# A transformer layer on one core: shared expert by two token tiles with stationary weights, router logits by four tiles, and a semaphore step for each bank of maxima

## The chip, the core and the metric

The kernel runs on one core of one Trainium2 chip, as one launch. The metric is the device time of that launch in microseconds (us). A core has TensorE (PE in the profile; its weight loads are listed apart as PEld), VectorE (DVE), ScalarE (ACT), GpSimd (POOL) and SyncE (SP, which here only issues DMAs). PSUM, where matmuls write, has eight banks of 512 fp32 columns.

## What is computed

The input is 8192 tokens (4 sequences of 2048) of width 512. The layer is post-norm: attention, residual, layernorm, then a mixture of experts, residual, layernorm. In short:

```python
q = rope(x @ Wq.T)            # 16 heads of 32
k, v = rope(x @ Wk.T), x @ Wv.T   # one head of 32, shared by all
attn = softmax(causal(q @ k.T * 32**-0.5)) @ v
x = layernorm(x + attn @ Wo.T)
scores = softmax(x @ gate_w)                      # 8 experts
sel = top_k(scores + expert_bias, 2)
for each token and chosen expert e, with s = scores[e]:
    h = silu(s*x @ w1[e]) * (s*x @ w3[e]);  routed += h @ w2[e]
out = silu(x @ sw1) * (x @ sw3) @ sw2 + routed    # sw: shared expert, width 448
x = layernorm(x + out)
```

## The kernel before, in words

A tile is 128 tokens; there are 64. Five programs follow each other, each a block with one instruction stream per engine, joined by semaphores.

**Projections** make q, k and v. **Attention** walks over 544 periods, one for each pair of a query tile and a key tile at or below the diagonal. In a period PE writes four banks of scores (`scores`, L559; two PSUM banks in turn), ACT turns them into probabilities, PE multiplies them by v (`values`, L602) and sums them (`sum_up`, L614). The softmax needs each row's maximum ahead of its scores, so PE also computes scores the other way round into four PSUM banks (`maxima`, L586) and DVE takes the largest of each bank (`largest`, L709, four reads for a unit of maxima). There are 544 units; a table made at build time hands one or two of them to each period, and the first few run ahead of the first scores. The four matmuls of a unit have 32 rows of contraction each, in four different row groups of the array. PE waits once for a unit, until DVE has read all four banks of the unit before, and DVE waits once, until the whole unit is written. Those on the diagonal add a mask matmul for each bank (L592).

**After attention** (`post_attention`), for each tile PE multiplies by Wo (`project`, L800, plain fp32: eight records of 512 columns), DVE adds the residual and normalises (L861 to L872), PE transposes the result (`turn_x1`, L808), ACT copies the transposition to SBUF and PE multiplies it by gate_w (`gate`, L815, output 128 x 8), which DVE stores (L877). The order of PE is project(t), gate(t-2), turn_x1(t-1); the output bank of project is free once DVE's addition L861 has read it.

**Routing** turns the logits into lists. **The experts** are three stages: a shared stage e5 for the first 20 tiles, the routed experts e6 for 136 tiles of gathered tokens, and a late shared stage e7 for the other 44 tiles. Matmuls of experts run in the type fp32r with each operand split in a rounded part and a rest; a product is three passes (high x high, high x rest, rest x high). For each tile of a shared stage PE transposes x (L1351, four), runs `up` (L1360, 24 matmuls with x stationary and 448 columns of weights moving), `down` of the tile before (L1378, 12 matmuls of 512 columns, the 448 rows cut in four of 112), and transposes the gated h (L1368, four). ACT and DVE split x and h in their parts in between. In e5 POOL scatters the lists with 128 indirect DMAs while PE works; e6 begins when the list has been read back (L1340) and e5's last results are stored. In e7 DVE also does 64 jobs, one per token tile (44 of its own, 20 kept from e5): add the routed rows (L1467), statistics (L1470, L1472), and a layernorm (L1487). `moments` and `normalise` of tiles k-1 and k-2 stand in DVE's order behind the work for tile k.

Weights of an expert are copied by SP into one of three slots of `wbuf` with two DMAs (L1078, L1297, L1564), in e6 from addresses held in registers, when the table says that a new expert begins. SP issues them ahead of the store of the same step.

```python
if m >= 1:
    pe.wait_ge(s_read, MBANKS * (m - 1) + banks[-1] + 1)
```

is the wait of a unit of maxima; `s_read` counts DVE's reads, `s_mx` the units that are written.

Of the kernel before, what the change touches and what calls it, by code (L numbers as in the profile page):

```python
# [5 lines left out]
def build(nc, B, T, HID, H, F, NE, TOPK,  # L6
# [32 lines left out]
    FP = F // KC  # L39
    W3, W2, WW = KC * F, 2 * KC * F, 2 * KC * F + KC * HID  # L40
# [272 lines left out]
    def attention():  # L313
# [106 lines left out]
        with ExitStack() as st:  # L420
# [34 lines left out]
            MX = 1  # L455
# [88 lines left out]
            def _(pe):  # L544
# [26 lines left out]
                def maxima(m, banks):  # L571
# [8 lines left out]
                    if m >= 1:  # L580
                        pe.wait_ge(s_read, MBANKS * (m - 1) + banks[-1] + 1)
                    diag = k + w == tile(g) * P + P
                    for i in range(n):
                        for j in banks:
                            rows = slice(j * D, (j + 1) * D)
                            mm = nc.tensor.matmul(psum[:, max_bank(j), i * w:(i + 1) * w], qm[r][rows, h + i, cols],  # L586
                                                  km[batch(g) % 2][rows, k:k + w],
                                                  start=(i == 0 or not diag), stop=not diag)
                    if diag:
                        for j in banks:  # L590
                            o = psum[:, max_bank(j), :].rearrange("p (i w) -> p i w", w=w)
                            mm = nc.tensor.matmul(o[:, :, w - P:w], identb[:, :], mask_q[:, 0:n, :],  # L592
                                                  start=False, stop=True)
                    mm.then_inc(s_mx, 1)
# [147 lines left out]
    def post_attention():  # L742
        with ExitStack() as st:
            wo = sb(st, "wo", [P, HG, HID])
            gw = sb(st, "gw", [P, KC, NE])
            at = sb(st, "at3", [P, 2, HG, P])
            xs = sb(st, "xs3", [P, 2, HID])
            xt = sb(st, "xt3", [P, 2, KC, P])
# [11 lines left out]
                                           sem(st, "s3_gc"))  # L760
            s_ln, s_var, s_std = sem(st, "s3_ln"), sem(st, "s3_var"), sem(st, "s3_std")
# [4 lines left out]
            def _(sp):  # L766
# [4 lines left out]
                sp.dma_start(gw[:, :, :], gate_w.rearrange("(c p) n -> p c n", p=P)).then_inc(s_w, 16)  # L771
# [23 lines left out]
            def _(pe):  # L795
# [15 lines left out]
                def gate(t, r):  # L811
                    pe.wait_ge(s_xc, t + 2)
                    pe.wait_ge(s_gc, t + 1)
# [7 lines left out]
                project(0, 0, 0)  # L821
                project(1, 0, 1)
                turn_x1(0, 0)
                with pe.Fori(1, NT // 2) as i:
                    for r in range(2):
                        t = 2 * i + r
                        project(t, i, r)
# [832 lines left out]
```

## Time and profile before

| | us |
|---|---|
| median of 3 runs (4713.98 to 4715.75) | 4714.29 |
| the profiled execution | 4711.46 |
| its span, first to last instruction | 4709.7 |

| stretch of the span | what runs | length, us |
|---|---|---|
| 25 to 281 | projections | 256 |
| 302 to 2491 | attention | 2189 |
| 2507 to 2817 | after attention | 310 |
| 2817 to 2863 | routing | 46 |
| 2863 to 3042 | e5, PE's part (POOL's to 3052) | 179 |
| 3064 to 4313 | e6 | 1249 |
| 4319 to 4709.7 | e7 | 391 |

Busy times overlap: a matmul's record spans its whole passage through the array, while the next one starts before it ends. So the distance from start to start tells what a matmul costs in a dense stream, not its record's length. "xN" is a number of records merged in one row, and the time beside it runs from the first start to the last end. In brackets stands the idle time ahead of a row and what ended it.

### The profile page before, as it was taken

To read this page: it belongs to the slowest core of one execution; us is meant where nothing else is said; L and a number is where in the kernel's file an instruction comes from. 1 tells how busy PE (TensorE), PEld (TensorE's weight loads), DVE (VectorE), ACT (ScalarE), POOL (GpSimd) and SP (SyncE) were. 2 spreads that over 40 slices of the span, in tenths; PEclk is the share of its full clock that TensorE was granted. 3 is DMA by queue.
4 is the path that set the end of the run, shared out by engine and by line. 5 is a ranking of instruction groups with operands and counts; after the bars stand their busy time and mean duration, and the time that the engine had idled before them with its cause. 6 is when DMAs were issued, how large, how long until landed. Compare 5 with 4: busy or idle time off the path is not lost. (4 is left out here: it accounts for less than half of the span.)

```text
span 4709.7 us, 74380 instructions
## 1 busy us (share of the span) xinstructions
PE 4355.7 (92%) x25547; PEld 2606.1 (55%) x25637; DVE 2587.5 (55%) x4264; ACT 1950.9 (41%) x3508; POOL 1944.6 (41%) x1367
## 2 busy tenths in 40 slices
PE   7958889999999999999998996899999999988999
PEld 6732223333333333333334555788888888877888
DVE  5437777788777878688753554222222222212777
ACT  2215456566665666566662111122222222222554
POOL 0015557667675677667671004611111111111555
PEclk9969899999999999999999998999999999999999
DMA  6742213242224322222114444221114111144555
GB/s 209 220 148 75 61 57 89 66 110 82 73 65 102 92 68 86 71 80 78 47 59 134 167 164 170 56 103 58 58 60 157 59 58 58 59 155 163 178 183 169
DMA packets 237609, 488.31 MB, mean 104 GB/s; under 512 B 27901, under 2 KB 97406, under 8 KB 233934
## 3 DMA queue, kind: packets, MB, share of 16 engines
q1 hardware_dynamic: 187698, 323.44, 19.5%
q0 software_dynamic: 49696, 161.96, 13.1%
q8 instruction: 140, 2.29, 0.2%
q14 instruction: 75, 0.61, 0.0%
HBM read 303.60 MB, written 181.18 MB: 103 GB/s over the span
## 5 line engine op out<-in xcount | busy, mean ns | idle before, releaser
L709 DVE TENSOR_REDUCE mparts<-psum 128x1 f32<-128x512 f32 (+2 forms) x2176 | 1348.2, 682 | 477.5 <-PE psum L586 281.7
L466 POOL TENSOR_TENSOR both<-probs 128x1024 f32<-128x1024 f32 x512 | 1218.9, 2402 | 739.5 <-ACT probs L658 738.5
L658 ACT ACTIVATE probs<-psum 128x512 f32<-128x512 f32 x2176 | 1188.4, 595 | 784.6 <-PE psum L559 590.7
L559 PE MATMUL psum<-qs,ks 97*128 97x512 f32 x2176 | 874.5, 474 | 16.0 <-DMA qs<-mrow 8.9
L559 PEld LDWEIGHTS psum<-qs,ks 97*128 97x128 f32 x2176 | 352.0, 193 | 706.9 <-ACT probs L658 570.0
L923 PE MATMUL psum<-wbuf,e_xh 128*128 x2176 | 642.3, 376 | 41.5 <-issue 40.0
L602 PE MATMUL psum<-probs,vs 128*32 128x512 f32 x4352 | 601.6, 626 | 1.8 <-ACT o_t L673 1.6
L1002 DVE SCALAR_TENSOR_TENSOR e_h<-psum,rlist,e_g 128x448 f32<-128x448 f32 x136 | 93.0, 684 | 678.8 <-ACT e_g L964 678.8
L923 PEld LDWEIGHTS psum<-wbuf,e_xh 128*128 128x128 f32 x2176 | 406.5, 191 | 101.1 <-issue 65.5
L1542 POOL COPY idx<-rlist 128x1 int32 x136 | 25.1, 184 | 957.9 <-PE psum L914 954.0
L586 PE MATMUL psum<-km,qm 32*128 32x512 f32 (+2 forms) x2816 | 288.3, 437 | 131.0 <-DVE mparts L709 110.1
L923 PE MATMUL psum<-wbuf,e_xl 128*128 x1088 | 402.9, 370 | 0.0
L964 ACT ACTIVATE e_g<-psum,rlist 128x448 f32<-128x448 f32 x136 | 86.5, 636 | 668.9 <-PE psum L923 668.9
L938 PE MATMUL psum<-wbuf,e_hh 112*128 x1088 | 353.0, 406 | 1.5 <-DVE e_hl L1013 1.5
L614 PE MATMUL psum<-both,ones 128*32 128x256 f32 x4096 | 335.3, 400 | 1.3 <-POOL both L466 1.3
L586 PEld LDWEIGHTS psum<-km,qm 32*128 32x128 f32 x2816 | 126.0, 188 | 320.2 <-DVE mparts L709 231.8
L1360 PE MATMUL psum<-wbuf,e_xh 128*128 128x448 f32 x1024 | 299.1, 374 | 2.8 <-DVE e_xl L1440 2.8
L720 DVE RECIPROCAL rden<-rden 128x128 f32<-128x128 f32 x256 | 240.0, 940 | 59.7 <-ACT rden L679 59.7
L1013 DVE TENSOR_TENSOR e_hl<-psum,e_hh 112x512 fp32r<-112x512 f32 x136 | 94.1, 692 | 299.4 <-ACT e_hh L973 299.4
L800 PE MATMUL psum<-wo,at 128*128 128x512 f32 x512 | 232.7, 597 | 17.0 <-DMA xs<-in_x 15.8
L923 PEld LDWEIGHTS psum<-wbuf,e_xl 128*128 128x128 f32 x1088 | 207.1, 190 | 17.0
L938 PEld LDWEIGHTS psum<-wbuf,e_hh 112*128 112x128 f32 x1088 | 194.4, 189 | 39.0 <-issue 1.8
(183 smaller groups left out, 5297.7 us busy)
## 6 DMA issues: line engine op xcount, KB each, us to landing
wbuf<-w_dram SPq DMA_DIRECT2D x20, 2816.0 KB, 13.8
qs<-q_dram POOLq DMA_DIRECT2D x96, 512.0 KB, 7.0
r_dram<-y SPq DMA_DIRECT2D x136, 256.0 KB, 2.0
raw<-in_w_all SPq DMA_DIRECT2D x64, 396.0 KB, 4.1
w_dram<-whi SPq DMA_DIRECT2D x64, 396.0 KB, 2.4
w_dram<-wlo SPq DMA_DIRECT2D x64, 396.0 KB, 3.2
xt<-in_x_t POOLq DMA_DIRECT2D x16, 1024.0 KB, 8.6
q_dram<-qhi SPq DMA_DIRECT2D x64, 256.0 KB, 2.9
```

Of the source, the lines that this page charges most:

```text
L466: pool.tensor_tensor(both[:, k % 2, u:u + 2, :], probs[:, a % RING, u:u + 2, :], probs[:, b % RING, u:u + 2, :], ALU.add).then_inc(s_both, 1)
L559: mm = nc.tensor.matmul(o, ks[batch(g) % 2][:, j * P:(j + 1) * P], qs[r][:, u * HG:(u + 1) * HG, column(g):column(g) + P], start=True, sto ...
L586: mm = nc.tensor.matmul(psum[:, max_bank(j), i * w:(i + 1) * w], qm[r][rows, h + i, cols], km[batch(g) % 2][rows, k:k + w], start=(i == 0 ...
L602: mm = nc.tensor.matmul(psum[u * D:(u + 1) * D, OUT, :], vs[batch(g) % 2][:, j, :], probs[:, p % RING, u, :], start=(j == 0), stop=(j == t ...
L614: mm = nc.tensor.matmul(psum[u * D:(u + 1) * D, DEN, col:col + width], ones[:, :], src[:, u, col:col + width], start=begin, stop=(end and ...
L658: nc.scalar.activation(probs[:, p % RING, u, :], psum[:, score_bank(n), :], ACT.Exp, scale=SCALE).then_inc(s_ex, 1)
L709: nc.vector.reduce_max(mparts[:, g % MB, j, h:h + n, c], psum[:, max_bank(j), :].rearrange("p (h w) -> p h w", w=w), axis=AX.X).then_inc(s ...
L720: nc.vector.reciprocal(r, r).then_inc(s_rden, 1)
L800: mm = nc.tensor.matmul(psum[:, 1, :], at[:, r, k, :], wo[:, k, :], start=(k == 0), stop=(k == HG - 1))
L923: mm = nc.tensor.matmul(psum[:, bank, 0:F], a[:, k, :], w(P, part, col + k * F, F), start=(k == 0 and n == 0), stop=(k == KC - 1 and n == 2))
L938: mm = nc.tensor.matmul(psum[:, YB, :], a[:, k, :], w(FP, part, W2 + k * HID, HID), start=(k == 0 and n == 0), stop=(k == KC - 1 and n == 2))
L1360: mm = nc.tensor.matmul(psum[:, bank, 0:F], a[:, c, :], weights(P, part, col + c * F, F), start=(c == 0 and m == 0), stop=(c == KC - 1 and ...
```

## The change

- In `maxima` each matmul waits for DVE's read of its own bank, and each bank signals on its own (`MX = MBANKS`); `largest` waits for the bank it reads.
- In `post_attention` the transposed x of four tiles is gathered in `xt` (columns of 512). `gate` runs for four tiles at once: chunk k of the contraction goes to column tile k of the array (output partitions 32k to 32k+31), so four matmuls of 512 columns leave four partial sums. DVE copies them (`take_parts`, 128 x 512), `pick` adds the four parts with a matrix of ones and turns them, and DVE stores 128 x 32 logits. The loop body is eight tiles long: gate after tiles 2 and 6, pick after 0 and 4; the other four have neither.
- Weights w2 are cut in blocks of 128 rows, the last one of 64 rows held twice (rows 64 to 127 repeat it). Copying an expert takes 18 DMAs in place of 2 (`expert_weights`), with the same number of bytes. In `down` the last block needs two passes, its stationary operand holding the rounded part above and the rest below: 11 matmuls for a tile, not 12. This holds for e6 too, where ACT and DVE split h in two instructions each.
- The shared stages take two tiles at a time (`expert_core`). In `up` the weights are stationary (128 columns) and x moves (256 columns): three full blocks of w1 and of w3, and a block with 64 columns of each (`w_both`), 84 matmuls for two tiles, whose output is h already transposed, so L1368's transpositions go. `down` is done a group later, with h stationary.
- e5 takes 24 tiles (`EARLY`), e7 40. e5 loads x six tiles ahead, not four. In e7 the jobs of a group are done two groups later, between DVE's steps on h.

```diff
-                    if m >= 1:
-                        pe.wait_ge(s_read, MBANKS * (m - 1) + banks[-1] + 1)
                     for i in range(n):
                         for j in banks:
+                            if i == 0 and m >= 1:
+                                pe.wait_ge(s_read, MBANKS * (m - 1) + j + 1)
...
+                            if i == n - 1 and not diag:
+                                mm.then_inc(s_mx, 1)
...
-                        dve.wait_ge(s_mx, m + 1)
+                        dve.wait_ge(s_mx, MBANKS * m + j + 1)
...
+                def gate(g, slot):
+                    pe.wait_ge(s_xc, 4 * g + 5)
+                    pe.wait_ge(s_part, g + 1)
                     for k in range(KC):
-                        mm = nc.tensor.matmul(psum[:, 3, 0:NE], xt[:, r, k, :], gw[:, k, :],
-                                              start=(k == 0), stop=(k == KC - 1))
+                        mm = nc.tensor.matmul(psum[k * D:(k + 1) * D, 3, :], gw[:, k, :], xt[:, slot, k, :],
+                                              start=True, stop=True)
...
+                def pick(g):
+                    pe.wait_ge(s_part, g + 2)
+                    pe.wait_ge(s_gc, g + 1)
+                    for m in range(4):
+                        mm = nc.tensor.matmul(psum[:, 4, m * NE:(m + 1) * NE], parts[:, m * P:(m + 1) * P], pick_sum[:, :],
+                                              start=True, stop=True)
...
+                def tiles(i, first):
+                    for j in range(8):
+                        project(8 * i + j, 4 * i + j // 2, j % 2)
+                        if not (first and j == 0):
+                            turn_x1(8 * i + j - 1, (j + 1) % 2)
+                        if j == 2 and not first:
+                            gate(2 * i - 1, 1)
...
+    def expert_weights(eng, wbuf, w_dram, dst, src, s):
+        for part in range(2):
+            eng.dma_start(wbuf[:, ds(dst + part * WW, W2)].bitcast(f32), w_dram[part, :, ds(src, W2)]).then_inc(s, 16)
+            pieces = [(b, 0, b * P) for b in range(KC)]
+            pieces.append((KC - 1, P // 2, (KC - 1) * P))
+            for b, p, f in pieces:
+                end = f + (P if b < KC - 1 else P // 2)
+                while f < end:
+                    c, q = f // FP, f % FP
+                    n = min(end - f, FP - q)
+                    eng.dma_start(wbuf[p:p + n, ds(dst + part * WW + W2 + b * HID, HID)].bitcast(f32),
+                                  w_dram[part, q:q + n, ds(src + W2 + c * HID, HID)]).then_inc(s, 16)
+                    f, p = f + n, p + n
...
+        def up(pe, n, w):
+            pe.wait_ge(s["xlo"], GT * n + GT)
+            for b in range(KC):
+                pe.wait_ge(s["h"], KC * n + b + 1)
+                for m in range(2 if b < LAST else 1):
+                    for c in range(KC):
+                        for i, (x, part) in enumerate(((xh, 0), (xh, 1), (xl, 0))):
+                            lhs = w(slice(0, P), part, m * W3 + c * F + b * P, P) if b < LAST else w_both[:, part, c, :]
+                            mm = nc.tensor.matmul(psum[:, b, m * GW:(m + 1) * GW], lhs, x[:, c, :],
+                                                  start=(c == 0 and i == 0), stop=(c == KC - 1 and i == 2))
+                mm.then_inc(s["up"], 1)
...
+                        for g in range(NG_):
+                            up(pe, g, w)
+                            if g + 1 < NG_:
+                                turn(g + 1)
+                            if g >= 1:
+                                down(pe, g - 1, (g - 1) % 2, w)
+                        down(pe, NG_ - 1, (NG_ - 1) % 2, w)
...
+                            todo = [(k, q) for k in group(g - 2) for q in range(begins[k], ends[k])] if late and g >= 2 else []
+                            for b in range(KC):
+                                gated(dve, g, b)
+                                for k, q in todo[len(todo) * b // (KC - 1):len(todo) * (b + 1) // (KC - 1)] if b < KC - 1 else []:
+                                    moments_of(k, q)
+                                rest_h(dve, g, g % 2, b)
...
                         if late:
-                            normalise(n - 2)
-                            moments(n - 1)
-                            normalise(n - 1)
+                            for k in range(n - 2 * GT, n):
+                                for q in range(begins[k], ends[k]):
+                                    moments_of(k, q)
+                                normalise(k)
```

PE in the middle of attention, the second half of a period, before (`qs,ks` are the operands of scores, `probs,vs` of values, `km,qm` of maxima, `both,ones` of the sums; `s2_read` counts DVE's reads of maxima, `s2_ex` ACT's exponentials):

```order
2274 L559 MATMUL psum<-qs,ks 128x512 [waits s2_ex] x2
2275 L586 MATMUL psum<-km,qm 128x512 [waits s2_read]
2276 L586 MATMUL psum<-km,qm 128x512 x3
2277 L614 MATMUL psum<-both,ones 32x256 [waits s2_both]
2278 L614 MATMUL psum<-both,ones 32x256 x3
```

and with the change:

```order
2077 L562 MATMUL psum<-qs,ks 128x512 [waits s2_ex] x2
2078 L590 MATMUL psum<-km,qm 128x512 [waits s2_read] x4
2079 L619 MATMUL psum<-both,ones 32x256 [waits s2_both]
2080 L619 MATMUL psum<-both,ones 32x256 x3
2081 L562 MATMUL psum<-qs,ks 128x512 [waits s2_ex] x2
```

Nothing has moved here; the one wait of the unit has become one on each of its four matmuls.

DVE in e7, one tile, before (`e_h` is the gated h, `e_hl` its rest, `e_xl` the rest of x, `e_y` the rows that are normalised, `e_o` the result):

```order
1457 L1436 TENSOR_TENSOR e_h<-psum,e_g 128x448 [waits e7_silu]
1458 L1440 TENSOR_TENSOR e_xl<-psum,e_xh 128x512 [waits e7_xhi]
1459 L1456 TENSOR_TENSOR e_y<-psum,e_xin 128x512 [waits e7_o,e7_dn]
1460 L1446 TENSOR_TENSOR e_hl<-psum,e_hh 112x512 [waits e7_hhi]
1461 L1481 RECIPROCAL e_rstd<-e_std 128x2 [waits e7_std]
1462 L1487 TENSOR_SCALAR e_o<-e_y,e_mv,e_rstd 128x512 [waits e7_st2,e7_rstd]
1463 L1487 TENSOR_SCALAR e_o<-e_y,e_mv,e_rstd 128x512 [waits e7_st0]
1464 L1467 TENSOR_TENSOR e_y<-e_y,e_g 128x512 [waits e7_gs,e7_y]
```

and with the change, the end of the last group:

```order
1640 L1045 TENSOR_TENSOR e_hl<-e_h,e_hh 128x256 [waits e7_hhi]
1641 L1040 TENSOR_TENSOR e_h<-psum,e_g 64x256 [waits e7_hlo,e7_silu]
1642 L1048 TENSOR_TENSOR e_hh<-e_h,e_hh 64x256 [waits e7_hhi]
1643 L1606 RECIPROCAL e_rstd<-e_std 128x2 [waits e7_std]
1644 L1612 TENSOR_SCALAR e_o<-e_y,e_mv,e_rstd 128x512 [waits e7_st0,e7_rstd]
1645 L1612 TENSOR_SCALAR e_o<-e_y,e_mv,e_rstd 128x512 [waits e7_st1]
1646 L1606 RECIPROCAL e_rstd<-e_std 128x1 [waits e7_std]
1647 L1612 TENSOR_SCALAR e_o<-e_y,e_mv,e_rstd 128x512 [waits e7_st2,e7_rstd]
1648 L1580 TENSOR_TENSOR e_y<-psum,wbuf 128x512 [waits e7_o,e7_dn] x4
1649 L1590 TENSOR_TENSOR e_y<-e_y,e_gs 128x512 [waits e7_gs,e7_y]
```

The jobs of the last four tiles (from row 1649 on, seven in all) now stand behind the last additions, which wait for the last down.

## Rows read from the trace of the kernel before

**Rows 1.** The page: busy time, share of the span and instructions of each engine.
```profile
PE 4355.7 (92%) x25547; PEld 2606.1 (55%) x25637; DVE 2587.5 (55%) x4264; ACT 1950.9 (41%) x3508; POOL 1944.6 (41%) x1367
```

**Rows 2.** The late stage by window: us, PE, PEld, DVE, ACT, POOL busy, PEclk, DMA share, GB/s.
```profile
4340.00:4709.70 369.70, 359.12 (x1857) 318.43 (x1856) 265.37 (x514) 184.12 (x253) 197.55 (x184) 0.99 0.55 175
```

**Rows 3.** PE's waits from 300 to 2500: us in total, times, longest us.
```profile
PE psum L586 <- DVE mparts L709: 110.1, 68, 4.1
```

**Rows 4.** Timeline in attention: start us, us, engine, line, operation [idle before <-releaser].
```profile
1506.11 0.51 PE L586 MATMUL psum<-km,qm 32*128 32x512 f32 x4 [1.50 <-DVE mparts L709]
1506.54 0.16 PEld L614 LDWEIGHTS psum<-both,ones 128*32 128x32 f32 x8 [0.25 <-issue]
```

**Rows 5.** Timeline ahead of the first scores: masks of a unit.
```profile
325.16 1.48 PE L592 MATMUL psum<-mask_q,identb 128*128 128x512 bf16 x3 [0.33 <-issue]
```

**Rows 6.** Timeline of one token tile after attention.
```profile
2702.32 3.60 PE L800 MATMUL psum<-wo,at 128*128 128x512 f32 x8
...
2705.76 0.95 PE L815 MATMUL psum<-gw,xt 128*128 128x8 f32 x8
...
2705.96 0.69 DVE L861 TENSOR_TENSOR y<-psum,xs 128x512 f32<-128x512 f32 x1 [1.59 <-PE psum L800]
...
2706.57 0.63 PE L808 MATMUL psum<-ident,x 128*128 128x128 f32 x4
...
2707.04 3.17 PE L800 MATMUL psum<-wo,at 128*128 128x512 f32 x7
```

**Rows 7.** Timeline of PE, one tile of the shared expert.
```profile
2960.42 0.71 PE L1378 MATMUL psum<-wbuf,e_hh 112*128 112x512 f32 x2
...
2963.25 0.60 PE L1368 MATMUL psum<-ident,e_h 128*112 128x128 f32 x4
2963.61 0.64 PE L1360 MATMUL psum<-wbuf,e_xh 128*128 128x448 f32 x2
...
2968.55 0.60 PE L1351 MATMUL psum<-ident,e_xin 128*128 128x128 f32 x4
...
2972.10 0.64 PE L1360 MATMUL psum<-wbuf,e_xh 128*128 128x448 f32 x2
```

**Rows 8.** Timeline at the start of an up step: weight loads (PEld), a matmul.
```profile
3031.48 0.30 PEld L1360 LDWEIGHTS psum<-wbuf,e_xh 128*128 128x128 f32 x2
...
3031.79 0.19 PEld L1360 LDWEIGHTS psum<-wbuf,e_xl 128*128 128x128 f32 x1
3031.98 0.36 PE L1360 MATMUL psum<-wbuf,e_xl 128*128 128x448 f32 x1
```

**Rows 9.** Timeline of the early stage: its first up, and the handover.
```profile
2865.79 1.11 PE L1360 MATMUL psum<-wbuf,e_xh 128*128 128x448 f32 x2 [1.41 <-DVE e_xl L1440]
...
3056.72 0.19 POOL L1542 COPY idx<-rlist 128x1 int32 x1 [3.94 <-ACTq L1529]
...
3063.80 1.11 PE L923 MATMUL psum<-wbuf,e_xh 128*128 x2 [1.49 <-DVE e_xl L1007]
```

**Rows 10.** Timeline of the late stage: first up, its end, last down matmul.
```profile
4321.76 1.11 PE L1360 MATMUL psum<-wbuf,e_xh 128*128 128x448 f32 x2 [1.41 <-DVE e_xl L1440]
...
4329.28 0.60 PE L1351 MATMUL psum<-ident,e_xin 128*128 128x128 f32 x4
...
4700.14 0.39 PE L1378 MATMUL psum<-wbuf,e_hl 112*128 112x512 f32 x1
```

**Rows 11.** Timeline of DVE behind the last down: two jobs in a row.
```profile
4701.95 0.69 DVE L1467 TENSOR_TENSOR e_y<-e_y,e_g 128x512 f32<-128x512 f32 x1
...
4703.61 0.69 DVE L1467 TENSOR_TENSOR e_y<-e_y,e_g 128x512 f32<-128x512 f32 x1
```

**Rows 12.** Groups by line: half-and-high passes of down, routed experts.
```profile
L938 PE MATMUL psum<-wbuf,e_hh 112*128 x1088 | 353.0, 406 | 1.5 <-DVE e_hl L1013 1.5
```

**Rows 13.** Weight DMAs of the routed experts: who waited (us, times), landing.
```profile
  PE psum L923: 20.1, 3
...
DMA to landing us min/median/max: 9.1/13.8/18.4
```

More of the change, by code:

```diff
@@ L817, in gate @@
                     mm.then_inc(s_g, 1)
-                pe.wait_ge(s_w, 80)
[L821 to L827, printed above, removed]
-                        gate(t - 2, r)
-                        turn_x1(t - 1, 1 - r)
-                gate(NT - 2, 0)
+                def pick(g):
[4 more added lines that the diff above has]
+                                              start=True, stop=True)
+                    mm.then_inc(s_pk, 1)
@@ new lines, in tiles @@
+                def tiles(i, first):
[5 more added lines that the diff above has]
+                            gate(2 * i - 1, 1)
+                        if j == 4 and not first:
+                            pick(2 * i - 1)
+                        if j == 6:
+                            gate(2 * i, 0)
+                        if j == 0 and not first:
+                            pick(2 * i - 2)
@@ L831, in _, with copy_x1 @@
+                pe.wait_ge(s_w, 80)
+                pe.wait_ge(s_init, 5)
+                tiles(0, True)
+                with pe.Fori(1, NT // 8) as i:
+                    tiles(i, False)
                 turn_x1(NT - 1, 1)
-                gate(NT - 1, 1)
+                pick(NT // 4 - 2)
+                gate(NT // 4 - 1, 1)
+                pick(NT // 4 - 1)
             @block.scalar
             def _(act):
-                def copy_x1(t, r):
+                def copy_x1(t, slot, m):
@@ L846, in _, with tiles @@
                 act.sem_inc(s_xc, 1)
-                root(0, 0)
-                root(1, 1)
-                copy_x1(0, 0)
-                with act.Fori(1, NT // 2) as i:
-                    for r in range(2):
-                        root(2 * i + r, r)
-                        copy_x1(2 * i + r - 1, 1 - r)
-                copy_x1(NT - 1, 1)
+                def tiles(i, first):
+                    for j in range(8):
+                        root(8 * i + j, j % 2)
+                        if not (first and j == 0):
+                            copy_x1(8 * i + j - 1, (j - 1) % 8 // 4, (j - 1) % 4)
+                tiles(0, True)
+                with act.Fori(1, NT // 8) as i:
+                    tiles(i, False)
+                copy_x1(NT - 1, 1, 3)
             @block.vector
@@ L1383, in _, with w @@
-                        pe.wait_ge(s_wl, 320 if late else 32)
-                        turn_x(0)
-                        up(0)
-                        turn_x(1)
-                        turn_h(0)
-                        for k in range(1, n):
-                            up(k)
-                            if k + 1 < n:
-                                turn_x(k + 1)
-                            down(k - 1)
-                            turn_h(k)
-                        down(n - 1)
+                        def w(rows, part, col, width):
+                            return wbuf[rows, part * WW + col:part * WW + col + width]
@@ new lines, in _ @@
+                        for t in range(GT):
+                            split_x(act, 0, t)
+                        for g in range(NG_):
+                            for b in range(KC):
+                                silu(act, g, b)
+                                split_h(act, g, g % 2, b)
+                            if g + 1 < NG_:
+                                for t in range(GT):
+                                    split_x(act, g + 1, t)
+                            if late and g >= 2:
+                                for k in group(g - 2):
+                                    root(k)
```

428 lines of the change are left out of this document (234 added, 194 removed).

## The prediction

> **What bounds the kernel now.** I read the page first: PE is busy 92% of the span, the others 55% or less [rows 1]. Then the windows, stage by stage: only in the late shared stage e7 does a second engine come near, DVE with 265.4 of 369.7 us, 72% [rows 2]. Then the waits: in attention PE waits for DVE's reads of maxima 68 times, 110.1 us in all [rows 3]. Then timelines of one tile in each stage, for start-to-start distances, because records of matmuls overlap. So the terms are PE's matmuls in a dense stream, and at the seams what PE waits for. The sum is made against the profiled execution (4711.5); the median of the runs shown is 2.8 above it. A change under 0.2% (9 us) could hardly be told from none.
>
> **Maxima.** The four matmuls of a blocked unit take 0.43 us to the next matmul [rows 4]: they run in four row groups and overlap. The unit wait ends when DVE has read the fourth bank. With a wait for each bank, three matmuls go during that wait, but the fourth still needs the fourth read, so the wait itself stays. What is left behind it is one matmul, about 0.23 (a 512-column matmul in a stream, below), not 0.43: 0.2 a time, 68 times, **-13**. On the units with masks ahead of the first scores DVE read only after all four masks, 0.43 apart [rows 5]; now it starts after the first. Four such units, two with masks of 512 columns (1.3 each) and two of 256 (0.6), of which the wider half lies ahead of the first scores: **-4**. Where PE isn't blocked I take nothing: the waits are already met and are part of the matmuls. Bounds: 0 (the wait only changes hands) and the whole -110. I stay near the lower one, since in the case shown DVE goes straight to other work and has no bubble to lose. The Trainium skill ("TensorE: Matmul & The Clock Gate", The cost: per-tile semaphore tail) speaks against this part: increments of concurrent tiles are said to serialise, some 26 ns for each. Three more for each of 544 units would be an estimate of 43 us the other way, if PE had to stand for them.
>
> **After attention.** A tile takes 4.72 us (2702.32 to 2707.04), of which project 3.44 (2702.32 to 2705.76), gate 0.81 and turn_x1 0.47 [rows 6]. In four of eight tiles gate goes. But project needs the bank that DVE's addition frees: its read starts at 2705.96 and takes 0.69, so 0.89 us of the 1.28 can't be saved, plus some 0.03 of semaphore. The wait that replaces gate costs 0.92-0.47 = 0.45, and a tile without gate saves 0.36: 32 x 0.36 = 11.5. The other half holds a pick, also eight records of a full weight load with 8 columns (0.81), or a gate of eight records of 512 columns in four column tiles, about 1.0 by the eight records of values in attention: 0.15 more, 16 times, 2.4. At the end pick, gate, DVE's copy and pick stand in a chain, +2. Sum **-7**.
>
> **Routed experts.** One of twelve down matmuls goes. Twelve take 2.83 (2960.42 to 2963.25), 0.227 each in the stream [rows 7]; 136 tiles by the count of records (1088 of the high passes, 8 a tile) [rows 12]: **-31**. ACT and DVE each get an instruction more for h, hidden by the next up (4.9 us). The weights now come by 18 DMAs. SP's issues (0.35 each and registers, some 8 us) end before its next store is due, a tile being 9 us. PE stood 20.1 us in three waits for such weights, and the last of a pair lands 18.4 us after its issue [rows 13], so bytes, not issues, set it; I take 2 us more for each of three or four: **+7** (0 to +30: all issue time added).
>
> **Shared stages.** A pair of tiles takes 16.98 now (2 x 8.49, 2963.61 to 2972.10) [rows 7]: up 4.94, x turned 0.35, down 2.83, h turned 0.36 each. New, for the pair: x turned 0.79, down 22 x 0.227 + 0.1 = 5.1, h turned 0. Up has 84 matmuls of 256 columns instead of 48 of 448, the same columns, but 36 more starts and loads. This distance decides the case. 448 columns take 0.2035 (0.61 for three), 512 take 0.2275. Scaled with the same 0.0165 on top, 256 take 0.123; on the line through both points, 0.131. The other question is whether a 128-column load keeps up. Its record is 0.19 long, but of two loads in 0.30 the second starts 0.11 after the first [rows 8], and eight full loads with 8-column matmuls passed in 0.81, 0.10 each [rows 6]. So a load holds the path for 0.11 and hides under 0.107 of columns, just. Bounds 0.11 and 0.203 (the load's record and the same rest: in the stream a load starts at 3031.79 and its matmul at 3031.98). I take 0.123, the load rows being nearest. Up is then 84 x 0.123 + 0.07 = 10.4, the pair 16.3: -0.7. Against it stands the same page of the skill (What overlaps and what doesn't): a weight load overlaps running matmuls only if its row group differs. By that the distance would be the sum of both. The rows disagree: at 448 columns 0.2035 is less than 0.187 of columns and 0.11 of load.
>
> *Late stage:* from first up to the end of last down 378.8 now (4321.76 to 4700.5) [rows 10]. New: 20 x 16.3 - 0.8, the slow first matmuls 2.6 (first up 7.52 against 4.94), 0.7 for the second tile's x, and 2.9 between the first two ups, where h and x are split with no down to hide it: 331.3, **-47.5**. DVE: 6.1 us a tile x 2, more jobs in each tile (64 in 40, not 44) and eight half-width steps make some 14 of 16.3, with waits for ACT's root behind. One group in five has four jobs, and there x's rest comes about 1 us late: **+5**. Behind the last down the seven jobs of four tiles now run alone, 1.66 each [rows 11] + 0.53 of layernorm, 0.64 a tile of root: 18, with addition and store 21.4 against 9.2: **+12**.
>
> *Early stage:* before, PE was done ahead of POOL's lists; 7.1 us lay between the index copy and the first routed up [rows 9]. Now 24 tiles: from 2865.8, 12 x 16.3 - 0.8 + 6.2 = 3066.8, addition and store 4.4, then 8.1: 3079.3 against 3063.8, **+15.5**. PE's cover of POOL is gone, and PE is what is late next. Sum of the shared stages -15.
>
> **Sum:** -17 -7 -31 +7 -15 = -63, so 4648.5 for the profiled execution, 4651 as a median.
>
> **Rivals.** *(1) Loads don't hide under 256 columns.* Distance 0.203: 84 x 32 = 2688 matmuls x 0.08 = +215, **4866**. It decides from 0.147 on, where the gain is used up. For it: load records of 0.19, and no fp32r stream of under 448 columns over all rows in the trace. Against it: the 0.10 and 0.11 above. 12%.
> *(2) Waits break up the four row groups.* If a matmul with a wait of its own starts only after the one before, a unit costs 0.91 in place of 0.43, +0.48 x 544 = +261, without the gain: **4929**. It decides from 0.15 a unit. For it: no row-tiled matmul with a wait of its own is in the trace. 5%.
> *(3) Increments cost PE.* Mechanism: each bank's signal delays the matmul behind. Were it a tenth of the distance between scores, 0.08 a unit, +44: **4695**. That is the skill's tail rule above, by rows only an assumption. 8%.
> *(4) DVE becomes the bound in e7.* Its jobs between the steps on h hold back x's rest each group, by 2 us: 20 x 2 = +40: **4691**. For it: 14 of 16.3 plus waits. 10%.
> *(5) The waits for maxima half vanish,* since DVE starts each unit sooner and falls behind less: -55 for -13: **4609**. 5%.
>
> **How the numbers follow.** The forecast holds 60%. Its own spread is 4605 to 4690 (the up distance by 0.008 each way is 22 us, weights +23, maxima +-13). The range takes in (3), (4), (5) and leaves out (1) and (2): 4600 to 4740. Faster by over 0.2% are the forecast, (3) to (5), less a few per cent where terms pile up: 0.78; slower (1) and (2): 0.17; same 0.05.
>
> **What would show it.** Distance of up matmuls 0.12 to 0.13, a pair in 16.3; about 0.92 between project's last slot and the next project where there is no gate; in maxima the waits for DVE near 100 us still, but one matmul behind them; a routed tile 0.23 shorter; e6's first up near 3055 (the gains before it taken off), 21 us behind the last down. An up distance above 0.147, or units of maxima over 0.6 us, would make it wrong.

## The result and the profile after

The changed kernel takes 4725.9 us (median of 12 runs, 4716.9 to 4731.2) where the kernel before takes 4711.0 (12 runs, 4697.9 to 4716.4). The ratio is 1.0034 [1.0025, 1.0044]: slower by 15 us, where the prediction had 63 us less. The profiled span is 4719.8 against 4709.7. Of the runs below, one execution of waits_only took 9190.6 us, about twice the others, which no trace explains; the times and ratios leave it out.

I divide both traces at the same places, PE's first matmul or transpose of each stage, and compare the lengths (us, worked out from the starts in the timelines of PE). "X turned" and "h turned" are the transpositions of x and of h.

| stretch | before | after | difference | forecast |
|---|---|---|---|---|
| start to first maxima | 302.1 | 303.5 | +1.4 | |
| attention, to its last matmul | 2188.2 | 2176.8 | -11.4 | -17 |
| from there to routing's matmul | 345.3 | 345.8 | +0.5 | -7 |
| routing, to e5's first x turned | 27.7 | 27.9 | +0.2 | |
| e5, to e6's first x turned | 197.9 | 207.7 | +9.8 | +15.5 |
| e6, to e7's first x turned | 1258.1 | 1271.9 | +13.8 | -24 |
| e7, to the end of the span | 390.4 | 386.3 | -4.2 | -30.5 |

Two stages hold most of the miss: e6 with 38 us and e7 with 26. The page still shows PE busy for 93%:

```profile
PE 4372.4 (93%) x26076; PEld 2577.1 (55%) x26077; DVE 2665.0 (56%) x4493; ACT 1924.7 (41%) x3720; POOL 1947.2 (41%) x1367
```

**PE's waits**, whole kernel after (us in total, times, longest us):

```profile
PE psum L1087 <- issue: 67.1, 81, 12.8
PE psum L996 <- DVE e_xl L1030: 27.5, 21, 3.1
...
PE psum L590 <- DVE mparts L714: 19.2, 24, 2.3
```

L1087 is up in e6; before, the same row had 40.0 us. L996 is up in the shared stages. L590 answers to [rows 3] and fell from 110.1 to 19.2 us, though attention is only 11.4 us shorter.

**A routed tile**, timeline of PE after: last part of down, h turned, next up, in the two tiles of one loop pass.

```profile
3503.44 0.60 PE L1095 MATMUL psum<-ident,e_h 128*128 128x128 f32 x4
3504.55 0.67 PE L1087 MATMUL psum<-wbuf,e_xh 128*128 x2 [0.51 <-issue]
...
3512.09 0.62 PE L1104 MATMUL psum<-wbuf,e_hh 128*128 x2
3512.56 0.60 PE L1095 MATMUL psum<-ident,e_h 128*128 128x128 f32 x4
3513.25 0.67 PE L1087 MATMUL psum<-wbuf,e_xh 128*128 x2
...
3522.32 0.67 PE L1087 MATMUL psum<-wbuf,e_xh 128*128 x2 [0.48 <-issue]
```

Down does have eleven matmuls. But h turned, worth 0.36 us in a stream, takes 1.11 and 0.69 to the next up. Before, the same two stood at 0.89 and 0.50:

```profile
3503.68 0.60 PE L930 MATMUL psum<-ident,e_h 128*112 128x128 f32 x4
3504.57 0.68 PE L923 MATMUL psum<-wbuf,e_xh 128*128 x2 [0.29 <-issue]
...
3512.79 0.60 PE L930 MATMUL psum<-ident,e_h 128*112 128x128 f32 x4
3513.29 0.67 PE L923 MATMUL psum<-wbuf,e_xh 128*128 x2
...
3522.41 0.67 PE L923 MATMUL psum<-wbuf,e_xh 128*128 x2 [0.28 <-issue]
```

The pair of tiles goes from 17.84 us to 17.77, not to 17.38. What down gave back, the gap took. The up of a tile begins at a fixed distance from something that is not down. DVE's timelines show from what, here for the first of these tiles, after and then before:

```profile
3501.53 0.68 DVE L1169 SCALAR_TENSOR_TENSOR e_h<-psum,rlist,e_g 128x448 f32<-128x448 f32 x1 [4.50 <-ACT e_g L1130]
```

```profile
3501.55 0.68 DVE L1002 SCALAR_TENSOR_TENSOR e_h<-psum,rlist,e_g 128x448 f32<-128x448 f32 x1 [4.53 <-ACT e_g L964]
```

From the end of this row, when h is there, to the next up it is 2.34 us in both kernels. Over 900 us of e6 the median is 2.33 us in one tile of two and 1.92 to 1.94 in the other, before as after, while the time from h to h turned fell from some 1.4 us to 1.2, by the saved matmul.

**The weights' DMAs**, SP's queue after at an expert of one tile:

```profile
4227.10 0.36 SPq L950 DMA_DIRECT2D wbuf<-w_dram  x1
4227.68 4.49 SPq L958 DMA_DIRECT2D wbuf<-w_dram  x8
4232.37 0.42 SPq L950 DMA_DIRECT2D wbuf<-w_dram  x1
4233.00 4.58 SPq L958 DMA_DIRECT2D wbuf<-w_dram  x8
```

The issues run from 4227.10 to 4237.6, 10.5 us. PE's waits for the pieces (who waited for L958: us, times; [rows 13] had 20.1 in 3):

```profile
  PE psum L1087: 33.0, 4
```

**The late shared stage**, timeline of PE after: x turned, down of the group before, then the next up, in a group of four jobs.

```profile
4445.95 1.04 PE L984 MATMUL psum<-ident,wbuf 128*128 128x128 f32 x8
4446.74 0.70 PE L1009 MATMUL psum<-wbuf,e_hh 128*128 128x512 f32 x2
...
4455.09 0.80 PE L996 MATMUL psum<-e_xh,wbuf 128*128 128x256 f32 x2 [3.09 <-DVE e_xl L1030]
```

The distances the prediction disputed came out as it said. Up takes 10.17 us (4435.77 to 4445.95), 0.121 a matmul; x turned 0.79; down 5.1; together 16.05 against a forecast of 16.3. What was missing is the wait behind it: 0.5 to 0.7 us ahead of most ups, and 3.0 to 3.1 four times, three of them in a group with four jobs (in the fourth, from 4633, DVE had first stood for a store of the output, and began the group late). After such a wait the up itself is often slow: the one from 4455.09 takes 12.81 us to the next x turned, not 10.17. DVE in that group:

```profile
4446.29 0.67 DVE L1590 TENSOR_TENSOR e_y<-e_y,e_gs 128x512 f32<-128x512 f32 x1
...
4447.94 2.10 DVE L1590 TENSOR_TENSOR e_y<-e_y,e_gs 128x512 f32<-128x512 f32 x1
...
4451.56 0.41 DVE L1040 TENSOR_TENSOR e_h<-psum,e_g 64x256 f32<-64x256 f32 x1
4452.44 1.27 DVE L1048 TENSOR_TENSOR e_hh<-e_h,e_hh 64x256 fp32r<-64x256 f32 x1 [0.48 <-ACT e_hh L1026]
4453.74 1.29 DVE L1030 TENSOR_TENSOR e_xl<-psum,e_xh 128x512 fp32r<-128x512 f32 x2
```

L1590 begins a job: there are two in the last step. h's last step (L1040, L1048) stands behind them, and the rest of the next x (L1030), for which PE waits, behind h's last step. Two of these rows are also longer than usual, the second L1590 with 2.10 us for 0.68 and L1048 with 1.27 for 0.42, and both stand beside an addition of POOL. No run parts this from the number of jobs.

**After attention**, timeline of PE, a tile with gate and one without ([rows 6] had 4.72 us):

```profile
2603.18 3.70 PE L810 MATMUL psum<-wo,at 128*128 128x512 f32 x8 [0.35 <-DVE y L891]
2606.72 0.60 PE L818 MATMUL psum<-ident,x 128*128 128x128 f32 x4
2607.25 1.06 PE L826 MATMUL psum<-xt,gw 128*32 128x512 f32 x8
2608.25 3.70 PE L810 MATMUL psum<-wo,at 128*128 128x512 f32 x8
2611.78 0.60 PE L818 MATMUL psum<-ident,x 128*128 128x128 f32 x4
2612.73 3.70 PE L810 MATMUL psum<-wo,at 128*128 128x512 f32 x8 [0.34 <-DVE y L891]
```

A tile with gate takes 5.07 us, one without 4.48, one with pick 4.79 (2612.73 to 2617.52). Eight tiles hold two, four and two of these: 37.64 us against 8 x 4.71 before. The saving and its price are equal.

### The profile page after: what moved, and what is told of

It is laid out like the page before. It is cut to its first block and busy times, and to the rows that moved or that the text cites. A ratio compares the mean times of both kernels' runs of the same rounds, so it can differ in the third digit from the quotient of the medians.

```text
span 4719.8 us, 76344 instructions
## 1 busy us (share of the span) xinstructions
PE 4372.4 (93%) x26076; PEld 2577.1 (55%) x26077; DVE 2665.0 (56%) x4493; ACT 1924.7 (41%) x3720; POOL 1947.2 (41%) x1367
## 5 line engine op out<-in xcount | busy, mean ns | idle before, releaser
L1087 PE MATMUL psum<-wbuf,e_xh 128*128 x2176 | 641.7, 376 | 76.4 <-issue 67.1
L1087 PEld LDWEIGHTS psum<-wbuf,e_xh 128*128 128x128 f32 x2176 | 406.6, 190 | 143.8 <-issue 111.7
L590 PE MATMUL psum<-km,qm 32*128 32x512 f32 (+2 forms) x2816 | 357.6, 439 | 49.6 <-POOL ones L478 20.8
L1087 PE MATMUL psum<-wbuf,e_xl 128*128 x1088 | 402.5, 370 | 0.0
L1104 PE MATMUL psum<-wbuf,e_hh 128*128 x1088 | 354.3, 407 | 5.3 <-DVE e_hh L1183 5.3
L996 PE MATMUL psum<-e_xh,wbuf 128*128 128x256 f32 x1536 | 289.3, 290 | 27.5 <-DVE e_xl L1030 27.5
L590 PEld LDWEIGHTS psum<-km,qm 32*128 32x128 f32 x2816 | 154.7, 189 | 275.6 <-DVE mparts L714 174.0
L996 PEld LDWEIGHTS psum<-e_xh,wbuf 128*128 128x128 f32 x1536 | 248.1, 198 | 36.8 <-DVE e_xl L1030 35.9
L1180 DVE TENSOR_TENSOR e_hl<-psum,e_hh 128x384 fp32r<-128x384 f32 x136 | 75.8, 558 | 288.0 <-ACT e_hh L1141 288.0
L996 PE MATMUL psum<-e_xl,wbuf 128*128 128x256 f32 x768 | 221.6, 288 | 0.0
```

The lines of the kernel that those rows point to most:

```text
L996: mm = nc.tensor.matmul(psum[:, b, m * GW:(m + 1) * GW], lhs, x[:, c, :], start=(c == 0 and i == 0), stop=(c == KC - 1 and i == 2))
L1087: mm = nc.tensor.matmul(psum[:, bank, 0:F], a[:, k, :], w(P, part, col + k * F, F), start=(k == 0 and n == 0), stop=(k == KC - 1 and n == 2))
L1104: mm = nc.tensor.matmul(psum[:, YB, :], a, w(rows, part, W2 + k * HID, HID), start=(n == 0), stop=(n == len(passes) - 1))
```

## Experiments

All were timed in five rounds against the kernel before, whose median was 4708 to 4709 us in each of the three sets. A ratio is to that. "Less than the changed kernel" is a difference of medians from different sets; the kernel before had 4711.0 in the changed kernel's, 2 to 3 us more. By the ratios the differences are 14 us for two_loads (17 by medians), 65 for early_regs (71), 27 for rotate_only (27), 85 for regs_loads (87) and 12 for e7_jobs (13). early_regs and regs_loads have 4 timed executions each, before_early_regs and combined 5, combined_x 6, the others 11 or 12. The times of one stage come from single traces; in attention alone, kernels with the same code there differed by up to 13 us between traces (2170.5 to 2183.9), so what attention is worth is read from the ratios.

### The parts alone: max_only and gate_only

max_only is the kernel before with the new attention code:

```
-                    if m >= 1:
-                        pe.wait_ge(s_read, MBANKS * (m - 1) + banks[-1] + 1)
...
+                            if i == 0 and m >= 1:
+                                pe.wait_ge(s_read, MBANKS * (m - 1) + j + 1)
...
+                            if i == n - 1 and not diag:
+                                mm.then_inc(s_mx, 1)
```

> The kernel before with the waits and increments for each bank of maxima alone. Theory A: this part gives what the end of attention shows in the trace after, some 11 us (the last product of values is 11.4 us nearer to the first score): 4700 against 4711 of the kernel before. Theory B: the prediction's 17 us (4694), and the rest of it is lost where the gate's stage begins. Theory C: the increments cost what the waits give, 4711 within 0.1%.

Measured: 4700.6 us, 0.9981 [0.9971, 0.9992]. That is 8 us less (4 to 14 by the interval): A's 11 lies inside, B's 17 and C's nothing do not.

gate_only is the kernel before with the new `post_attention`.

> The kernel before with the new stage after attention alone. The trace after shows that stage in 311 us against 310 before. Theory A: the gate's matmuls stood beside work that PE has to wait for anyway (DVE's addition frees the bank of the next projection), so 0 to +2 us. Theory B: the prediction's -7 us holds, and the stage looked longer after only because its first loads came late (17.8 us of waits for them): -5 to -8.

Measured: 4711.8 us, 1.0009 [1.0000, 1.0017]: 3 us more (0 to 8 by the interval), near theory A. The prediction's -7 is excluded.

### Fewer transfers: two_loads

The host lays out w2 in 128-row blocks, so the piecewise loads go:

```
+        for b in range(KC - 1):
+            down[:, b] = w2[b * P:(b + 1) * P]
+        down[0:P // 2, KC - 1] = down[P // 2:P, KC - 1] = w2[(KC - 1) * P:]
...
-    LW = 16 * 18
+    LW = 16 * 2
```

> The changed kernel with w2 laid out in 128-row blocks, the last 64 rows twice, already in the input, so that an expert's weights come by 2 transfers again and not 18. Theory A: the 18 issues of some 0.55 us each stand one behind the other and put off the weights of the last one-tile experts; a cycle of 20 us goes back to 17: 11 to 16 us less than the changed kernel, with the three long waits ahead of the first up of an expert near 9, 5 and 5 us again. Theory B: the bytes set it and the waits come from elsewhere: 0 to 3 us less.

Measured: 4709.0 us, 1.0004 [0.9994, 1.0014], 17 us less than the changed kernel. PE's waits at the three one-tile experts, timeline of two_loads:

```profile
4226.98 1.11 PE L1077 MATMUL psum<-wbuf,e_xh 128*128 x2 [9.47 <-issue]
...
4243.72 1.11 PE L1077 MATMUL psum<-wbuf,e_xh 128*128 x2 [6.85 <-issue]
...
4260.81 1.11 PE L1077 MATMUL psum<-wbuf,e_xh 128*128 x2 [7.05 <-issue]
```

and after:

```profile
4227.85 1.11 PE L1087 MATMUL psum<-wbuf,e_xh 128*128 x2 [12.85 <-issue]
...
4247.85 1.11 PE L1087 MATMUL psum<-wbuf,e_xh 128*128 x2 [9.33 <-issue]
...
4268.24 1.11 PE L1087 MATMUL psum<-wbuf,e_xh 128*128 x2 [9.51 <-issue]
```

A cycle of 20 us went back to 17. Theory A holds: the issues count. The waits did not fall quite to the old 9, 5 and 5: the tile itself is shorter, so PE comes sooner and waits the difference. In the traces e6, to the start of the last row of down, takes 1251.7 us before, 1265.3 after and 1248.4 here. So with the extra DMAs out of the picture the eleventh-for-twelfth matmul is worth 3 us in e6, not 31.

### Where the saved matmul went: early_regs, rotate_only, before_early_regs

In up, PE loads two registers from a table (what to wait for, and where the weights are). They stood in its stream behind turn_h's wait for h. early_regs turns the loop by one step and loads them ahead of that wait:

```
-                    up(t)
+                    w = weights_of(pe, t, True)
+                    turn_h(t - 1)
+                    up(t, *w)
                     turn_x(t + 1, i + 1, r)
                     down(t - 1, weights_of(pe, t - 1, False))
-                    turn_h(t)
```

The wait for the weights themselves stays at the start of up.

> The changed kernel, but in the routed stage PE loads the registers with the place of the next tile's weights ahead of its wait for h, not behind turn_h. Theory A: the gap ahead of a routed up (0.3 us in one tile of two, 0.5 in the other, grown by as much as the saved down matmul was worth) is PE's sequencer, which begins these register loads only when h is there: the gap goes, the pair of tiles takes 17.3 us or less in place of 17.8, and the kernel 30 to 50 us less. Theory B: the gap is the branch of the loop or the fetch of instructions, and stays: within 5 us of the changed kernel.

Measured: 4654.5 us, 0.9895 [0.9878, 0.9911], 71 us less than the changed kernel and more than expected. The gap is gone:

```profile
3503.86 0.62 PE L1104 MATMUL psum<-wbuf,e_hh 128*128 x2
3504.32 0.60 PE L1095 MATMUL psum<-ident,e_h 128*128 128x128 f32 x4
3504.68 0.66 PE L1087 MATMUL psum<-wbuf,e_xh 128*128 x2
```

h turned takes 0.36 us to the next up, in both tiles. A tile takes 8.33 us and a pair 16.67, where the changed kernel's pair has 17.77. From h to up it is now 1.53 us.

rotate_only separates the two things that early_regs did. It has the turned loop, but `w = weights_of(pe, t, True)` behind `turn_h(t - 1)`.

> The changed kernel with the routed loop turned as in early_regs (turn_h, up, x turned, down), but with the register loads behind turn_h's wait for h, where the changed kernel has them. It parts early_regs' gain of 71 us in two: the loads' place, and the branch of the loop, which stood between turn_h and up in one of two tiles. Theory A (loads): both tiles of a pair keep a gap of 0.3 us ahead of up, 8.7 us each; the 0.4 us more of the branch tile goes: 25 to 30 us less than the changed kernel, 4697 to 4701. Theory B (branch): tiles of 8.35 us, all of early_regs' gain, 4655. Theory C: the branch tile keeps its 9.1: no change, 4726.

Measured: 4698.5 us, 0.9976 [0.9960, 0.9992], 27 us less than the changed kernel: theory A. Timeline of rotate_only:

```profile
3513.27 0.60 PE L1095 MATMUL psum<-ident,e_h 128*128 128x128 f32 x4
3513.93 0.67 PE L1087 MATMUL psum<-wbuf,e_xh 128*128 x2
```

In the medians 0.71 and 0.73 us here in the two tiles of a pair, and 1.92 from h to up in both: the 0.4 us that one tile of two had on top went with the branch. So the 71 us part into some 27 for the loop's branch between turn_h and up, and some 44 (0.32 a tile) for register loads behind the wait for h. The length of e6 in the traces, free of what attention scatters, says about the same: 1271.9 us in the changed kernel, 1242.2 in rotate_only, 1194.0 in early_regs, so 30 and 48 us.

> The kernel before, with the registers of the next tile's weights loaded ahead of the wait for h. Theory A (the sequencer starts the register loads only when h is there): the gaps ahead of up go here too, a tile takes up 4.98 + x turned 0.36 + twelve downs 2.87 + h turned 0.36 = 8.57 us in place of 8.92, so 48 us less over 136 tiles: 4663. That makes the gap common to both kernels, and the eleventh-for-twelfth matmul worth 0.23 a tile only where it is gone. Theory B (the new down order or the new weights made the gap): within 10 us of the kernel before.

Measured: 4658.0 us, 0.9895 [0.9881, 0.9909], 51 us less than the kernel before (a tile takes 8.58 us: 3507.79 to 3516.37). The loop is turned here as well, so this is the branch and the loads together. Theory A: the bound was in both kernels. With it removed, e6 takes 1200.9 us with twelve matmuls. regs_loads, which adds the two transfers to early_regs, takes 1172.2 there with eleven: 28.7 us less, near the prediction's 31 at last.

> The changed kernel with both: registers early, and an expert's weights in 2 transfers. If the two causes are separate, their gains add: 71 + 17 us less than the changed kernel's 4726, so near 4638. If the waits for the weights only fill time that the registers had hidden, or the other way round, 4645 to 4660.

Measured: 4638.9 us, 0.9854 [0.9839, 0.9869], 87 us less than the changed kernel where the sum was 88 (by the ratios 85 and 79). Within the noise the gains add, so the two causes are separate.

### The late shared stage: e7_jobs, combined, combined_x

e7_jobs places DVE's jobs otherwise in the last stage:

```
+                                for k, q in todo[b:b + 1] if b < KC - 1 else []:
+                                    moments_of(k, q)
...
                                     rest_x(dve, g + 1, t)
+                            for k, q in todo[KC - 1:]:
+                                moments_of(k, q)
```

> The changed kernel; in the late shared stage DVE takes one job in each of three steps, the fourth of a four-job group after the rest of the next x, adds x1 ahead of the normalising, and does the jobs of the last group but one during the last down. Theory A: the waits of 3.1 us ahead of an up in five of twenty groups come from the two jobs in one step: they fall to 0.7, and the slow clock behind four of them (1.4 to 2.6 us each) goes as well; with 4 us from the end this gives 18 to 26 us less than the changed kernel. Theory B: DVE is full in those groups, the wait only moves to the next group: 0 to 8 us less.

Measured: 4712.6 us, 1.0009 [0.9999, 1.0020], 13 us less than the changed kernel. That is between A and B, so neither is shown as it stands. In e7, PE's waits for the rest of x fell from 23.6 us (longest 3.1) to 14.6 (longest 2.4, at the stage's second up), and the wait ahead of the last down from 3.6 to 0.7. But another wait grew: for the loads of x, from 6.0 us once to 14.2 in four times. Two views of e7, the changed kernel and e7_jobs (us in total, times, longest):

```profile
PE psum L996 <- DVE e_xl L1030: 23.6, 19, 3.1
PE psum L984 <- DMA wbuf<-x_dram: 6.0, 1, 6.0
PE psum L1009 <- DVE e_y L1580: 3.6, 1, 3.6
```

```profile
PE psum L996 <- DVE e_xl L1030: 14.6, 19, 2.4
PE psum L984 <- DMA wbuf<-x_dram: 14.2, 4, 5.8
```

> The changed kernel with registers early, 2 transfers for an expert's weights, the old stage after attention (gate for each tile) and the new order of DVE's jobs in the late shared stage. By the sum of the single effects: 4726 - 71 - 17 - 3 - 20 = 4615. Above 4630 the effects overlap.

Measured: 4620.7 us, 0.9809 [0.9795, 0.9824]. The sum was 4615; with the 13 us measured for e7_jobs in place of 20 it is 4622. So the effects add.

combined_x has ACT and DVE split the next x ahead of the last step's h:

```
+                                if b == KC - 1 and g + 1 < NG_:
+                                    for t in range(GT):
+                                        rest_x(dve, g + 1, t)
                                 rest_h(dve, g, g % 2, b)
```

> The kernel 'combined', but in both shared stages ACT and DVE split the next two tiles' x ahead of the last step's h. Theory A: the wait of 0.5 to 0.7 us ahead of nearly each up there (13.8 us in the late stage, some 6 in the early) is only the place of x in DVE's order: it goes, 15 to 20 us less than combined, 4601 to 4606. Theory B: DVE is behind by its jobs, not by this order: the wait stays above 0.3 a group, within 6 us of combined's 4621.

Measured: 4605.2 us, 0.9772 [0.9745, 0.9800], 15.5 us less than combined: theory A in the late stage. e7, from x turned to the end, goes from 377.5 to 362.1 us, which is all of it. My 6 us in the early stage were wrong: nothing changed there (206.4 and 206.9), since without jobs there is no wait to remove. Waits of PE in e7 of combined_x:

```profile
PE psum L926 <- DMA wbuf<-x_dram: 14.2, 4, 5.9
PE psum L938 <- DVE e_xl L972: 4.0, 3, 1.6
```

This is the fastest kernel of the study, 103 us below the kernel before. What PE waits for next is the loads of x (L926), behind stores in SP's order; that was not tried.

### Waits or signals in attention: waits_only and incs_only

waits_only has PE's four waits and one signal a unit; incs_only has four signals and one wait.

> The kernel before; PE waits for each bank of maxima by itself, but still signals once a unit. Theory A: the 8 us come from matmuls that start while DVE still reads the later banks: 3 to 8 us less than the kernel before, most of what both together give. Theory B: DVE's earlier start (the signals) gives it: within 2 us of the kernel before.

> The kernel before with a signal for each bank of maxima, PE waiting as before. If three more signals in each of 544 units cost PE (the prediction's third rival): 10 us or more slower than the kernel before. If DVE's earlier start pays and signals are free: 3 to 6 us less. If neither: within 2 us.

Measured: waits_only 4706.8 us (11 executions), 0.9986 [0.9967, 1.0005]; incs_only 4696.3 us, 0.9973 [0.9956, 0.9989]. Signals alone give a gain of 12 us (5 to 21 by the interval), more than the 3 to 6 expected, and do not cost 10. The waits alone give none that can be told; theories A and B of waits_only both lie inside its interval. The three intervals overlap, so which share each has in max_only stays open. One part is settled by the traces: from the first matmul of maxima to the first scores it takes 28.2 us before and 28.0 with the waits alone, 24.3 with the signals alone and 23.8 in the changed kernel. Those 4 us come from the signals. PE's waits for DVE in attention, incs_only and then waits_only:

```profile
PE psum L586 <- DVE mparts L710: 99.4, 62, 4.1
```

```profile
PE psum L586 <- DVE mparts L709: 25.9, 28, 2.3
```

The kernel that lost 84 us of this wait is not the faster one. With a wait for each bank the idle time stands inside overlapping matmul records, as in this unit of waits_only, which takes 2.00 us to the next matmul (1508.34) where an unblocked one takes 0.44:

```profile
1506.34 2.07 PE L586 MATMUL psum<-km,qm 32*128 32x512 f32 x4
```

From 340 us on, the idle time ahead of all units of maxima falls from 52.3 us before to 2.2 in waits_only, while the units themselves, from first start to the next matmul's, grow from 357.0 to 409.0. It is gone from the column and not from the kernel.

## Why the prediction was wrong, step by step

**Maxima (-17).** Measured -8 us (max_only). The refusal to count the 110 us was right: most of them vanish from the view for nothing. The sign I named for it was wrong: the view should have stayed near 100 us and shows 19.2. The mechanism was partly wrong: the -13 priced the waits, and waits_only shows no gain that can be told (its interval reaches from 16 us less to 2 more), while incs_only shows that DVE's earlier start suffices. The -4 at the masks, which is that start, was right. Rival (5), the waits' real end, did not come.

**Rival (3), signals cost PE,** is ruled out: incs_only with three more signals in each unit is faster, not 44 us slower. The Trainium skill ("TensorE: Matmul & The Clock Gate", The cost: per-tile semaphore tail) would have made it slower, by my estimate from its figure; if increments do serialise, PE doesn't stand for them here. Rival (2), +261 us, is ruled out by waits_only and max_only, and an unblocked unit with a wait for each bank still takes 0.44 us.

**After attention (-7).** Measured +3 (gate_only); +0.5 us in the changed kernel's trace and +2.4 in gate_only's. Three sizes were off. A tile without gate saves 0.23, not 0.36: project takes 3.53 where it took 3.43 when gate and not x turned came behind it. Gate's tile costs 0.36 more, not 0.15, for x turned takes 0.53 in front of it. Pick's costs 0.08 more, not nothing.

**Routed experts (-31).** This step failed first and by most. 0.227 us in the stream is a true price for a matmul, and the trace with the registers early gives it (28.7 us). But I took the tile for a dense stream because PE was busy 92%, and passed over the gap ahead of every second up. The chain that set a tile's length was up, silu, h, the register loads (and in one tile of two the branch) and the next up: 1.9 and 2.3 us from h to up in both kernels. Down lay beside it, and its term was worth 3 us, not 31 (two_loads). Its shortening could only lengthen the gap. The view that would have told: start-to-start distance from turn_h to up, 0.50 and 0.88 us before, where four transposes cost 0.36.

**Weights (+7).** Measured 17 (two_loads), inside the bounds, but the reason I gave for staying low was wrong. That the last of a pair lands 18.4 us after its issue does not exclude that later pieces add their issue time, which they did: 2.5 to 3.4 us of wait for each of three one-tile experts and the slow start behind it, 11 us in all there (from the first issue near 4206 to the end of e6: 121.3 against 110.5 us); the other 6 us are spread ahead of that.

**Shared stages (-15).** Measured +5.6 by the table (+9.8 and -4.2). The disputed term, 0.123 for an up matmul, was right: 0.121. Rival (1) is out. So is the rule I set against it (the same page of the Trainium skill, What overlaps and what doesn't) as I had read it: at 0.107 us of columns and 0.11 of load a sum would be 0.217. The early stage came out 6 us better than forecast (+9.8 for +15.5): a pair took 15.96 us. The late stage came out 26 us worse. From first up to the end of last down it takes 359.5 us and not 331.3 + 5. The dense part is 320.2 (20 x 16.05 - 0.8); the waits for x's rest add 25.2 from start to start, slow ups 8.6 in four groups (12.23, 12.81, 12.67 and 11.58 for 10.17), the last down 5.3 (3.56 idle, 1.7 slow). The failed step is the +5, with x's rest "about 1 us late" in one group of five. Of rival (4) the mechanism was right, the size half: DVE's jobs and h's last step stand ahead of x's rest, and moving them (e7_jobs, combined_x) took most of the waits away, from 23.6 us to 4.0. The tail was right: 23.4 us behind the last down, forecast 21.4.

Together: +5.6 maxima, +7.5 after attention, +37.8 e6, +26.3 e7, -5.7 e5 and +1.6 elsewhere make the 73 us between the forecast -63 and the traces' +10. The +5.6 is from two single traces and smaller than the scatter of attention between traces; max_only puts it at +9.

## What to carry to other kernels

A busy share of 92% does not say that removing work from the busy engine helps. Look for the one gap that recurs in each pass, however short, and ask what it hangs on: if that is not the work you remove, the gap takes the saving.
Work of an engine's own sequencer (register loads, a branch) goes ahead of its waits, not behind them. Here both together were worth 51 us on the kernel before.
Time that leaves the column of waits is gained only if the stage ends sooner.

## What the runs showed of the hardware

- **Register loads on PE behind a wait are visible:** in rotate_only, up begins 1.92 us after h is there, and the 1.2 us of down and 0.36 us of transposes that PE still has in hand leave some 0.36 us of a tile open (0.71 and 0.73 us from h turned to up, where the transposes take 0.36). A loop's branch there costs some 0.4 us more in one of two tiles. Ahead of the wait the loads cost nothing that shows: 8.33 us a tile.
- **A DMA issue by SP for a piece of weights takes some 0.54 us from start to start** in e6, where its offset comes from a register (eight in 4.49), though the record of one is some 0.33. In the three experts' weights loaded ahead of e6, where the offsets are fixed, the median is 0.49, so the register is the smaller part of it.
- **DVE beside POOL:** an addition of POOL in e7 takes 1.30 us (64 of them). L1600 on two columns took 1.33 to 1.53 us in 18 of the 19 times that it stood beside one, as in the rows below, and 0.17 in the five others. But L1600 on one column kept its 0.15 in all 16, and L1595 its 0.18 in all 23, so it is not every DVE instruction. No run here took POOL's additions away, so that one holds up the other is read from the times, not shown.

```profile
4444.36 1.35 DVE L1600 TENSOR_SCALAR e_var<-e_mv 128x2 f32<-128x2 f32 x1
4444.37 1.30 POOL L1499 TENSOR_TENSOR e_gs<-wbuf 128x512 f32<-128x512 f32 x1
```

- **PE's clock after a short wait:** the granted clock over e7 is 0.94. Three of the four slow ups (11.6 to 12.8 us) stand behind waits of 3.0 to 3.1 us, with a granted clock of 0.76, 0.78 and 0.86 over the up, and one is the stage's first (0.81). A fourth wait of 3.1 was followed by an up of 10.17 at 1.00, and the ups behind waits of 0.4 to 0.7 took 10.17 as well.
